# Expert weights read by TensorE through a register instead of from a copied ring

## What was changed

TensorE reads weights and bias straight from `table`, at an offset that it loads into a register itself, once for the first product (`he`) and once for the second (`yt`). The ring `mine` keeps only the 8 parameters, still copied by ScalarE. The copy of the transposed rows out of PSUM moves from VectorE to ScalarE. The bias product no longer stands behind the wait for that copy. The lags of clamp, sigmoid and gate grow by one step each. Pool waits for `ye_ready` only at even tiles, there for both tiles of a pair.

```diff
--- before.py
+++ after.py
@@ -297,7 +297,7 @@
 
         assert taken[0] <= 10304
         taken[0] = 4 * TILES * XW
-        mine = [in_bdt(TW) for _ in range(RING)]
+        mine = [in_bdt(TB1 - TPAR) for _ in range(RING)]
         xeT = [in_bdt(128) for _ in range(2)]
         teT = [in_bdt(128) for _ in range(2)]
         te = [in_bdt(IH) for _ in range(2)]
@@ -574,7 +574,8 @@
             staged(pool, CHUNKS, [(shift, 2), (dispatch_second, 7), (rstd, 4), (dispatch_first, 6)], 4, CHUNKS)
 
             def scatter(n, s):
-                alone(pool, ye_ready, n + 1)
+                if s % 2 == 0:
+                    alone(pool, ye_ready, n + 2)
                 pool.indirect_dma_start(
                     out=ys_d, out_offset=bass.IndirectOffsetOnAxis(ap=place[s].bitcast(I32), axis=0),
                     in_=ye[s], in_offset=None).then_inc(ye_out[s], 16)
@@ -711,11 +712,16 @@
                 i = rowe.bitcast(I32)
                 i = i[0:1, n:n + 1] if isinstance(n, int) else i[0:1, bass.ds(n, 1)]
                 c = act.value_load(i, min_val=0, max_val=(E - 1) * TW)
-                act.activation(mine[s], table[:, bass.ds(c, TW)], ACT.Copy).then_inc(mine_ready, 1)
+                act.activation(mine[s], table[:, TPAR:][:, bass.ds(c, TB1 - TPAR)], ACT.Copy).then_inc(mine_ready, 1)
 
             def sigmoids(n, s):
                 act.wait_ge(ge_ready, n + 1)
-                act.activation(ee[s], ge[s], ACT.Sigmoid, scale=mine[s][:, TPAR + 5:TPAR + 6]).then_inc(ee_ready, 1)
+                act.activation(ee[s], ge[s], ACT.Sigmoid, scale=mine[s][:, 5:6]).then_inc(ee_ready, 1)
+
+            def xet_copy(n, s):
+                act.wait_ge(xet_ps, n + 1)
+                after(act, he_ps, n - 1)
+                act.activation(xeT[s % 2], bank(s % 2)[:, 0:128], ACT.Copy).then_inc(xet_sb, 1)
 
             def tet_copy(n, s):
                 act.wait_ge(tet_ps, n + 1)
@@ -738,7 +744,7 @@
             act.wait_ge(b1e_in, 16)
 
 
-            staged(act, ETILES, [(y_copy, 8), (fetch, 0), (sigmoids, 3), (tet_copy, 6)], RING)
+            staged(act, ETILES, [(y_copy, 8), (fetch, 0), (xet_copy, 0), (sigmoids, 4), (tet_copy, 6)], RING)
 
             def store_out(n, s):
                 act.wait_ge(f_ready, n + 1)
@@ -926,26 +932,35 @@
 
             pe.wait_ge(map_ready, 1)
 
+            pe.wait_ge(table_ready, 1)
+            pe.wait_ge(b1e_in, 16)
+
+            def entry(n):
+                i = rowe.bitcast(I32)
+                i = i[0:1, n:n + 1] if isinstance(n, int) else i[0:1, bass.ds(n, 1)]
+                return pe.value_load(i, min_val=0, max_val=(E - 1) * TW)
+
             def xet(n, s):
                 pe.wait_ge(xe_in[s], landed(n, s, RING))
                 pe.transpose(bank(s % 2)[:, 0:128], xe[s][:, 0:D], ident).then_inc(xet_ps, 1)
 
             def he(n, s):
-                pe.wait_ge(xet_sb, n + 1)
-                pe.wait_ge(mine_ready, n + 1)
+                c = entry(n)
                 after(pe, ue_ready, n - 1)
                 o = bank(2 + s % 2)[:, 0:2 * IH]
-                pe.matmul(o, onesb, mine[s].bitcast(BF16)[:, 2 * TB1:], start=True, stop=False)
-                pe.matmul(o, xeT[s % 2], mine[s][:, TW1:TW2], start=False, stop=True).then_inc(he_ps, 1)
+                pe.matmul(o, onesb, table[:, TB1:][:, bass.ds(c, IH)].bitcast(BF16), start=True, stop=False)
+                pe.wait_ge(xet_sb, n + 1)
+                pe.matmul(o, xeT[s % 2], table[:, bass.ds(c, TW2)], start=False, stop=True).then_inc(he_ps, 1)
 
             def tet(n, s):
                 pe.wait_ge(te_ready, n + 1)
                 pe.transpose(bank(4 + s % 2)[0:IH, 0:128], te[s % 2], ident).then_inc(tet_ps, 1)
 
             def yt(n, s):
+                c = entry(n)
                 pe.wait_ge(tet_sb, n + 1)
                 after(pe, ye_ready, n - 1)
-                pe.matmul(bank(6 + s % 2)[:, 0:D], teT[s % 2], mine[s][:, TW2:TPAR],
+                pe.matmul(bank(6 + s % 2)[:, 0:D], teT[s % 2], table[:, TW2:][:, bass.ds(c, TPAR - TW2)],
                           start=True, stop=True).then_inc(ye_ps, 1)
 
 
@@ -1269,16 +1284,13 @@
             dve.tensor_tensor(table3[0:IH, :, TW2:TPAR], table3[0:IH, :, TW2:TPAR],
                               par[0:IH, 0:E, 1].unsqueeze(2).to_broadcast([IH, E, D]), ALU.mult).then_inc(table_ready, 1)
 
-            def xet_copy(n, s):
-                dve.wait_ge(xet_ps, n + 1)
-                dve.tensor_copy(xeT[s % 2], bank(s % 2)[:, 0:128]).then_inc(xet_sb, 1)
-
             def clip_e(n, s):
                 dve.wait_ge(he_ps, n + 1)
+                dve.wait_ge(mine_ready, n + 1)
                 if not isinstance(n, int) or n >= RING:
                     dve.wait_ge(ye_out[s], (n - s) * 2)
                 dve.tensor_tensor(place[s].bitcast(I32), xe[s][:, D:XW], cols(w("place"), n, 1), ALU.max)
-                h, p = bank(2 + s % 2), mine[s][:, TPAR:]
+                h, p = bank(2 + s % 2), mine[s]
                 dve.tensor_scalar(ge[s], h[:, 0:IH], p[:, 0:1], p[:, 1:2], ALU.min, ALU.max).then_inc(ge_ready, 1)
                 dve.tensor_scalar(ue[s], h[:, IH:2 * IH], p[:, 2:3], p[:, 3:4], ALU.min, ALU.max).then_inc(ue_ready, 1)
 
@@ -1287,10 +1299,10 @@
                 dve.tensor_tensor(ee[s], ge[s], ee[s], ALU.mult).then_inc(m_ready, 1)
                 dve.wait_ge(m_ready, n + 1)
                 after(dve, tet_ps, n - 1)
-                dve.scalar_tensor_tensor(te[s % 2], ue[s], mine[s][:, TPAR + 4:TPAR + 5], ee[s], ALU.add, ALU.mult).then_inc(te_ready, 1)
-
-
-            staged(dve, ETILES, [(clip_e, 2), (xet_copy, 0), (gate_e, 4)], RING)
+                dve.scalar_tensor_tensor(te[s % 2], ue[s], mine[s][:, 4:5], ee[s], ALU.add, ALU.mult).then_inc(te_ready, 1)
+
+
+            staged(dve, ETILES, [(clip_e, 3), (gate_e, 5)], RING)
 
             def combine(n, s):
                 dve.wait_ge(g_in[s], (n - s) * 8 + 32)
```

## The program it belongs to

```python
x = layernorm(h)                                    # 8192 padded rows of 128
w, idx = top_k(softmax(x @ gate_w + gate_b), 2)     # 2 of 16 experts for each row
w = w / sum(w)
he = x @ expert_w1[e] + expert_b1[e]                # 128 -> 2 x 96, gate and up
g = clip(he[..., ::2], -gate_clamp[e], gate_clamp[e])
u = clip(he[..., 1::2], -up_clamp[e], up_clamp[e])
te = g * sigmoid(g * alpha[e]) * gate_scale[e] * (u + up_shift[e])
oe = te @ expert_w2[e] + expert_b2[e]               # 96 -> 128
out = h + sum(w * oe) + shared_expert(x)
```

## Baseline

| What | Value |
|---|---|
| Time, median of 3 runs | 691.81 us (691.43 to 692.15) |
| The profiled execution: its time, its span | 690.82 us, 689.0 us |
| Busy share of the span: PE, DVE, ACT, POOL | 72%, 80%, 60%, 60% |
| Chain that ended last, by engine | DVE 48%, issue 19%, POOL 10%, PE 10%, DMA 7% |
| Stretch 500 to 560 us: busy PE, DVE, ACT, POOL | 48.68, 56.90, 48.43, 40.94 us |

### One profiled run, no edit

How to read it: one execution, slowest core, us unless ns; L and a number is a source line. 1 busy time by engine, 2 the same in 40 slices (tenths; PEclk the granted TensorE clock), 3 DMA queues, 4 the chain that set the end, 5 groups by cost and what they waited for, 6 DMA issues and landing times.

```text
span 689.0 us, 21015 instructions
## 1 busy us (share of the span) xinstructions
PE 499.3 (72%) x6274; PEld 368.7 (54%) x6274; DVE 553.2 (80%) x2073; ACT 415.2 (60%) x1069; POOL 410.2 (60%) x457
## 2 busy tenths in 40 slices
PE   4777586789999999999767542787888878777000
PEld 3665344456777777777656521566666666566000
DVE  2887405569999999999999763999999999898296
ACT  4578644456666666666435323787878887777253
POOL 3688801221677777767776772566666666667354
PEclk9999778999999999999999765999999999999555
DMA  4133212332333333333311624333333333222698
GB/s 133 46 93 89 88 37 90 112 105 87 111 117 112 108 117 111 110 111 110 125 48 41 201 84 74 87 93 93 93 91 93 91 97 91 82 85 64 183 328 240
DMA packets 90723, 73.59 MB, mean 107 GB/s; under 512 B 9631, under 2 KB 77727, under 8 KB 90527
## 3 DMA queue, kind: packets, MB, share of 16 engines
q1 hardware_dynamic: 71135, 49.50, 24.4%
q0 software_dynamic: 8832, 17.93, 7.9%
q10 hardware_dynamic: 10688, 5.25, 2.8%
HBM read 36.57 MB, written 36.07 MB: 105 GB/s over the span
## 4 chain that ended last, share of the span: by engine, by line
DVE 48%; issue 19%; POOL 10%; PE 10%; DMA 7%; ACT 3%; DVEq 2%; SPq 1%; ACTq 0%; POOLq 0%
DVE bdt L1283 7%; POOL xs_d L561 5%; DVE SS L1097 4%; DVE bdt L1274 4%; DVE bdt L1287 3%; POOL bdt L539 3%; PE ps L835 2%; DVE small L1105 2%; DVE bdt L1280 2%; DVE QVP L1115 2%; DMA bdt<-ys_d 2%; DVE small L1123 2%; DVE bdt L1282 2%; DVE gc L1211 1%; DVE uc L1215 1%
## 5 line engine op out<-in xcount | busy, mean ns | idle before, releaser
L578 POOL DMA_INDIRECT ys_d<-bdt x144 | 140.5, 975 | 82.9 <-issue 56.0
L561 POOL DMA_INDIRECT xs_d<-bdt,small x128 | 136.1, 1063 | 35.9 <-issue 35.2
L714 ACT ACTIVATE bdt<-QVP 128x424 f32 x144 | 80.2, 557 | 48.1 <-issue 45.4
L549 POOL TENSOR_TENSOR SS<-SS,small 128x512 f32<-128x512 f32 x32 | 32.9, 1048 | 93.7 <-DVE small L1101 93.7
L939 PE MATMUL ps<-bdt 128*128 128x192 f32 x288 | 76.6, 349 | 0.0
L943 PE MATMUL ps<-W,bdt 128*96 128x128 f32 x144 | 45.4, 316 | 41.6 <-DVE bdt L1290 38.8
L835 PE MATMUL ps<-Kb,QVP 32*32 32x128 f32 x2048 | 71.8, 278 | 0.0
L644 ACT ACTIVATE bdt<-ps 128x512 f32<-128x512 f32 x64 | 38.1, 597 | 49.4 <-PE ps L835 49.4
L835 PEld LDWEIGHTS ps<-Kb,QVP 32*32 32x32 f32 x2048 | 53.6, 108 | 16.3 <-issue 15.9
L948 PE MATMUL ps<-bdt 128*128 128x128 f32 x288 | 57.9, 283 | 0.0
L718 ACT ACTIVATE bdt<-bdt 128x96 f32<-128x96 f32 x144 | 51.8, 360 | 10.0 <-DVE bdt L1282 10.0
(11 more groups left out here) (210 smaller groups left out, 1325.5 us busy)
## 6 DMA issues: line engine op xcount, KB each, us to landing
bdt<-xs_d SPq DMA_DIRECT2D x144, 64.5 KB
bd_d<-bdt SPq DMA_DIRECT2D x16, 528.0 KB, 3.5
BD<-bd_d SPq DMA_DIRECT2D x32, 256.0 KB
bdt<-ys_d SPq DMA_DIRECT2D x32, 256.0 KB, 3.9
res_d<-bdt SPq DMA_DIRECT2D x32, 128.0 KB, 2.2
res<-res_d SPq DMA_DIRECT2D x16, 256.0 KB, 7.9
out<-bdt ACTq DMA_DIRECT2D x16, 256.0 KB, 4.0
ys_d<-bdt POOLq DMA_INDIRECT x144, 2.3
```

Source lines behind the costliest of these rows:

```text
L561: pool.indirect_dma_start(out=xs_d, out_offset=bass.IndirectOffsetOnAxis(ap=sl32[s].bitcast(I32)[:, k * TILES + t:k * TILES + t + 1], axis=0),
L578: pool.indirect_dma_start(out=ys_d, out_offset=bass.IndirectOffsetOnAxis(ap=place[s].bitcast(I32), axis=0), in_=ye[s], in_offset=None).the ...
L714: act.activation(mine[s], table[:, bass.ds(c, TW)], ACT.Copy).then_inc(mine_ready, 1)
```

## On the chip

Change in run time: +15.9%.

The changed kernel takes 803.36 us (median of 4 runs, 803.01 to 804.55); the kernel before, timed beside it, 691.98 us (691.43 to 693.7). The ratio is 1.159 (95% interval 1.156 to 1.162): slower by 111 us, far outside the forecast range of 669 to 712 us.

What follows compares the result with a forecast made beforehand. The prediction took Pool to bound the expert stage at about 1.33 us a tile after VectorE's 1.44: 144 x 0.11 = 16 us saved, cut to 9 us, from 692 to 683 us, range 669 to 712.

Steps and rivals of the forecast that it cites:

- next limit: Expert stage: after VectorE at about 1.25 us a tile, Pool sets the pace at about 1.33 us.
- the two register loads on TensorE: Two loads a tile, priced at 0.30 us each from ScalarE's gaps before L714; TensorE's queue hides them only in part.
- the 7 us that it took back: Expert stage: deduction for the later start of even tiles and delays on TensorE, leaving 9 us of the 16 us.
- Pool's saving of 16 us: Expert stage, if Pool sets the pace: 144 x 0.11 = 16 us to be won.
- The rival: Both loads open on TensorE: 1.77 us a tile, 739 us; a third of each hidden, 711 us. Slower overall: chance 0.38.
- Pool's wait for pairs: Before scatters Pool loses 0.44 us each beside 0.96 us work; with every second wait gone, 1.40 becomes about 1.33 us.
- the late start of even tiles: Pool's scatters: even tiles wait for their neighbour, one reason for cutting the 16 us saving to 9 us.
- Moving the copy of the turned rows to ScalarE: Expert stage: taking this copy (L1274) off VectorE brings VectorE alone from 1.44 to about 1.25 us a tile.
- without becoming the limit: ScalarE swaps a 424-column copy for one of 8 and one of 128; its starts sum to less, so it shouldn't bind.

## Looking back

### Why the prediction was wrong

It forecast 683 us and expected Pool to be the next limit; the time was 803.4 us against 692.0 before, and TensorE is the limit.

**The main cause: TensorE's sequencer**, which carries out the engine's register instructions and waits between its matmuls. Taking the register loads and the addresses made from them off TensorE, with all else of the change kept (TensorE then reads expert 0's weights for every tile), gave 715.8 us in one run. That is 87.5 of the 111.4 us lost. In a stretch at full clock a tile takes 2.01 us in the changed kernel, with the array idle behind each of the two loads, 0.21 and 0.30 us.

**The step that failed: the two register loads on TensorE were put at almost nothing.** The forecast let Pool set the pace, priced a load at 0.30 us, said that TensorE's queue can hide the loads "only in part", and yet left them no more than a share of the 7 us that it took back from Pool's saving of 16 us. The price was read from ScalarE's idle time before its copy; that is only the part which stands open there, as ScalarE's own sequencer has a load of 0.28 us, register work of 0.15 us and an assertion of 0.02 us. On TensorE the load is 0.30 us, the register work 0.15 us and the assertion 0.02 us, and with the pauses of about 0.06 us after each they take some 0.65 us of the sequencer. The same sequencer passes on the products: at full clock a product's weight load starts 0.05 us after the register instruction ahead of it. Between two products there isn't so much array work to cover the loads. Two loads added to the kernel before, with their values thrown away, took it from 691.0 to 761.3 us (one run).

**What the prediction left out: the addresses.** Three products a tile read at a register's address. Without the loads, with addresses worked out from the loop's counter, they cost 10 us (725.8 against 715.8 us, one run each); on top of the loads they cost 47.5 us (803.4 us against 755.8 us with the loads kept and their values unused, one run). The instructions are 0.042 + 0.046 + 0.060 = 0.15 us a tile, and with a pause of 0.05 us behind each they take 0.30 us of the sequencer, x 144 = 43 us. The tiles agree: from 450 to 650 us a tile takes 1.92 us on average with the loads alone and 2.25 us in the changed kernel, and among tiles at full clock alone it is 1.91 against 2.16 us (medians 1.79 and 2.11). So some 0.25 of the 0.33 us stands at full clock. The granted clock is lower too (0.80 against 0.97 between 480 and 530 us), but little is left for it: the median at half clock is 2.12 us. No run isolated that rest.

**The rival got nearest.** The forecast named it: both loads open on TensorE, 1.77 us a tile and 739 us. It had the limit right and the size too small: 2.20 us a tile were measured. Its sum adds the loads to TensorE's busy time, and that form doesn't fit the trace either: at full clock the matmuls stand idle for only 0.51 us a tile, and what fills the 2.01 us is the sequencer's own work, the passing on of the matmuls included. The rival should have had the larger chance: that the queue hides a load was assumed, and no row of the kernel before showed it.

**Pool's wait for pairs: the wrong sign.** The forecast counted a shorter gap before every second scatter, which would take a tile from 1.44 to 1.33 us and save 16 us, and took some back for the late start of even tiles. But VectorE clamps tile n only when the scatter of tile n - 8 has landed, 2.3 us after its issue. A pair's first tile starts late and lands late. Without the loads and addresses on TensorE the pairs cost 34 us (715.8 us with them, one run, against 682.0 us with one wait for each tile); with the loads TensorE hides nearly all of it (803.4 against 797.7 us, not told apart).

**What held.** Moving the copy of the turned rows to ScalarE, the narrow copy and the later clamp do make room together; which of them does was not tried alone. With the loads, the addresses and the pairs taken away the kernel took 682.0 us against 691.5, a ratio of 0.988 (0.983 to 0.994), and 1.38 us a tile instead of 1.44. ScalarE took on the work without becoming the limit: from 480 to 530 us it was busy for 39.2 us and VectorE for 44.8. That this time lies next to the 683 us of the forecast is luck: the forecast's saving came from the pairs, which this kernel doesn't have.

In the order in which the runs build on each other the ledger is: copies and lags -9.5 us, pairs +34, loads +40, addresses +47.5. Another order would share it out otherwise, since each limit hides behind the next one: with the pairs and the loads in place, but no addresses, VectorE still waited 37.0 us for landed scatters and 19.7 us for TensorE between 450 and 620 us, and the same two loads cost 70 us in the kernel before.

The Trainium skill ("TensorE: Matmul & The Clock Gate", section "Architectural detail: the array is 16× 32×32, not 1× 128×128") gives TensorE a queue 64 deep that pulls weight loads ahead of running matmuls. The trace agrees where the array is slower than the sequencer: at half clock the second product's weights are loaded from 513.61 us on, while the transpose's matmul runs until 513.85, and the matmuls have no gap. At full clock, at 501.95 us, the weights come 0.50 us after the previous weight load and 0.20 us after the array has fallen idle, as the sequencer is then the slower part. The Trainium skill ("DMA: Bandwidth & Descriptors", Latency and other measured facts) puts a `tensor_load` at no less than about 600 ns; here the instruction takes 303 ns on TensorE, about half, and the measurement decides.

### What to carry to other kernels

A register load is not idle time on one engine but work of that engine's sequencer: count the load, the register work behind it, the assertion on its bounds and an address instruction for each operand, with the pauses between them, here about 0.65 us for each load and 0.1 us for each address. Then ask whether the engine that gets it has long enough instructions to cover it. Here ScalarE carried one load a tile in both kernels, beside instructions of 0.2 to 0.6 us and idle time of its own; TensorE, with seven short matmuls a tile, couldn't carry two. When a wait is merged over two tiles, follow the ring to who waits for the late one to land: the 34 us lost here were on another engine than the wait that was saved.

### What was not expected of the hardware

- A register load whose value is used by nothing takes as long in the sequencer as one that is used: TENSOR_LOAD had a median of 299 ns in a stretch of the kernel that threw its values away, 303 ns in the changed kernel.
- Small instructions add up unevenly. Three address instructions a tile cost 10 us where other waits set the pace and 47.5 us where the sequencer was kept busy by two loads.
- TensorE's granted clock fell from 1.00 to 0.50 in the midst of the expert stage, and rose again, time after time. Before one fall there was a gap of 0.79 us ahead of the product at 506.77 us and gaps of about 0.5 us at each of the next loads (PE busy 0.73 of 2 us from 506 to 508); by 510 us the clock was at 0.50. From 511.5 us on the array ran without a gap, and by 518 us it was back at 1.00. From 450 to 600 us it fell nine times, about once in each pass of the loop of eight steps (17.8 us), soon after the two slow tiles at the loop's turn. In the kernel before, where the tile at the loop's turn takes only 1.7 to 1.8 us, it stayed at 1.00 from 440 to 600 us. The half clock cost a tile hardly any time, since the sequencer had been the limit: a median of 2.12 us against 2.11.
